# Keys and values as five full-row fp32r matmuls per product, with idle matmuls ahead of them

## The diff under test

The two layers get the same form. The context and both weights are loaded raw; ScalarE copies them to fp32r upper parts, VectorE subtracts to make lower parts. The 64 remaining feature rows are loaded twice, to both halves of the partitions: one half of `k2` or `v2` holds one part of the weight's end and the other half the other, so that each matmul uses all 128 rows. A product is then five fp32r matmuls (three of `split3`, two of the ends). TensorE first runs 28 idle matmuls on zeros, and in layer 0's table stage 14 and 8 more on expert weights. The 16 products of layer 1 all run after L660; ScalarE and VectorE share the emptying of their banks. The places of the new buffers are left out of the diff.

```diff
-        pw_k, pw_v, pw_q, pw_o = sem("wk_loaded"), sem("wv_loaded"), sem("wq_loaded"), sem("wo_loaded")
+        pw_c, pw_k, pw_k2, pw_v2, pw_v = (sem(f"{n}_loaded") for n in ("ctx", "wk", "wk_end", "wv_end", "wv"))
+        kv_hi, kv_lo = sem("kv_inputs_hi"), sem("kv_inputs_lo")
...
+        upper, lower = slice(0, DC - P), slice(DC - P, P)
...
-        KV_RANKS, KV_COUNTS, KV_SPREAD = 3, 6, 12
-        KV_IN = {-1: (12, 13), 1: (14,), 2: (15,)}
...
-                yield ctx0[:], ctxT[0:P, :], pw_k
-                yield wk_sb[0], wk[l][0:P, :], pw_k
-                yield ctx_k[1], ctxT[P:DC, :], pw_k
-                yield wk_sb[1], wk[l][P:DC, :], pw_k
-                yield wv_sb[0], wv[l][0:P, :], pw_v
-                yield ctx_v[1], ctxT[P:DC, :], pw_v
-                yield wv_sb[1], wv[l][P:DC, :], pw_v
+                yield c_raw[:, 0], ctxT[0:P, :], pw_c
+                yield c_raw[upper, 1], ctxT[P:DC, :], pw_c
+                yield c_raw[lower, 1], ctxT[P:DC, :], pw_c
+                yield k1_raw[:], wk[l][0:P, :], pw_k
+                yield k2_raw[upper], wk[l][P:DC, :], pw_k2
+                yield k2_raw[lower], wk[l][P:DC, :], pw_k2
+                yield v1_raw[:], wv[l][0:P, :], pw_v
+                yield v2_raw[upper], wv[l][P:DC, :], pw_v2
+                yield v2_raw[lower], wv[l][P:DC, :], pw_v2
                 yield wqT_sb[:], wqT[l].rearrange("(j p) d -> p j d", p=P), pw_q
...
+            def turn_over(n, w, m):
+                for _ in range(n):
+                    mm(SC[0][:], w, m, start=True, stop=True)
+            pe.wait_ge(c_set, 3)
+            turn_over(28, idle[:, 0:P], idle[:])        # idle: bf16 zeros, 512 columns
...
                         if i == 0:
-                            pe.wait_ge(pw_k, 64 * (l + 1))
+                            pe.wait_ge(kv_lo, LOWS * l + 4)
                         if i == PAIRS:
-                            pe.wait_ge(pw_v, 48 * (l + 1))
+                            pe.wait_ge(kv_lo, LOWS * (l + 1))
+                        if i >= len(KV_BANKS):
+                            kv_read(pe, l, i - len(KV_BANKS))
...
-                        for k in range(2):
-                            m = mm(kv_bank(l, i)[:, 0:BK], w[k][:, cols], c[k], start=(k == 0), stop=(k == 1))
+                        split3(ps, hi[:, cols], lo[:, cols], c_hi[:, 0], c_lo[:, 0], True, False)
+                        mm(ps, ends[:, cols], c_hi[:, 1], start=False, stop=False)
+                        m = mm(ps, ends[:, cols], c_lo[:, 1], start=False, stop=True)
                         m.then_inc(kv_mm, 1)
...
-                    if l == 0 and isinstance(s.i, int) and s.c == NT + 4:
-                        keys_and_values(1, 0, KV_RANKS)
...
                 mm(XB[:, 0:E], one_b[:], msum[:, NT % 2, :], start=True, stop=True).then_inc(cnt_d, 1)
                 if l == 0:
-                    keys_and_values(1, KV_RANKS, KV_COUNTS)
+                    pe.wait_ge(whi_d, 1)
+                    turn_over(14, W[:, 0, 0, 0:P], W[:, 0, 0, 0:F])
                 pe.wait_ge(tab_d, TAB * l + 22)
                 mm(XB[:, E:E + 3 * MT], ones[:], diag[:].rearrange("p k t -> p (k t)"), start=True, stop=True).then_inc(all_d, 1)
                 if l == 0:
-                    keys_and_values(1, KV_COUNTS, KV_SPREAD)
+                    turn_over(8, W[:, 0, 0, 0:P], W[:, 0, 0, 0:F])
+                    keys_and_values(1)
                 end_phase(pe)
...
+            def kv_inputs_high(l):                      # ScalarE
+                for landed, n, hi, raw in ((pw_c, 3, c_hi, c_raw), (pw_k, 1, k1_hi, k1_raw),
+                                           (pw_k2, 2, ends_hi[lower], k2_raw[lower]), (pw_v, 1, v1_hi, v1_raw),
+                                           (pw_v2, 2, ends_hi[upper], v2_raw[upper])):
+                    act.wait_ge(landed, 16 * n * (l + 1))
+                    f(hi[:], raw[:], ACT.Copy).then_inc(kv_hi, 1)
+            kv_inputs_high(0)
             act.wait_ge(c_load, 16 * 7)
             f(tg[:], gcol[:], ACT.Tanh).then_inc(c_tanh, 1)
...
+            def kv_inputs_low(l, which):                # VectorE
+                def low(lo, raw, hi, k):
+                    dve.wait_ge(kv_hi, HIGHS * l + k)
+                    v.tensor_tensor(lo, raw, hi.bitcast(F32), ALU.subtract).then_inc(kv_lo, 1)
+                if "context" in which:
+                    low(c_lo[:], c_raw[:], c_hi[:], 1)
+                if "keys" in which:
+                    low(k1_lo[:], k1_raw[:], k1_hi[:], 2)
+                    dve.wait_ge(pw_k2, 32 * (l + 1))
+                    v.tensor_copy(k2[upper], k2_raw[upper]).then_inc(kv_lo, 1)
+                    low(k2[lower], k2_raw[lower], ends_hi[lower], 3)
+                if "values" in which:
...
+            kv_inputs_low(0, ("context", "keys", "values"))
             dve.wait_ge(c_load, 16 * 7)
             dve.wait_ge(c_tanh, 1)
...
+                if l == 0:
+                    kv_inputs_low(1, ("context",))
                 dve.wait_ge(all_d, l + 1)
...
+                if l == 0:
+                    kv_inputs_low(1, ("keys", "values"))
                 weights_low(LO_AT[NT + 3][0])
+                if l == 0:
+                    keys_and_values(1)
                 end_phase(dve)
```

More of the change, by code:

```diff
@@ L67 @@
 CTX_OVER = 176
+HIGHS, LOWS = 5, 7
 CUT = 1408
@@ L139, in build @@
         c_tanh, c_bias = sem("tanh_done"), sem("bias_scaled")
-        pw_k, pw_v, pw_q, pw_o = sem("wk_loaded"), sem("wv_loaded"), sem("wq_loaded"), sem("wo_loaded")
+        pw_c, pw_k, pw_k2, pw_v2, pw_v = (sem(f"{n}_loaded") for n in ("ctx", "wk", "wk_end", "wv_end", "wv"))
+        pw_q, pw_o = sem("wq_loaded"), sem("wo_loaded")
+        kv_hi, kv_lo = sem("kv_inputs_hi"), sem("kv_inputs_lo")
         z_set, kz_d = sem("v_zeroed"), sem("k_placed")
@@ L174, in build, with raw_and_made @@
         sb("ahead_w", [P, past - 2 * KZ], F32, early)
[L175 to L178, removed]
+        sb("ahead_q", [P, v_at + PAIRS * BK - past], F32, early)
         wqT_sb = sb("wqT_sb", [P, PAIRS, D], F32, early)
-        ctx0 = sb("ctx0", [P, BK], F32, early)
-        ctx1 = sb("ctx1", [P, BK], F32, early)
         early.close()
-        ctx_k, ctx_v = [ctx0[:], ctx1[0:DC - P]], [ctx0[:], ctx1[DC - P:P]]
+        def raw_and_made(name, shape, on):
+            one = ExitStack()
+            raw = sb(f"{name}_raw", shape, F32, one)
+            one.close()
+            return raw, sb(f"{name}_made", shape, F32R, on)
+        WK = [P, H * HD]
+        early = ExitStack()
+        sb("ahead_l", [P, past], F32, early)
+        v1_raw, v1_lo = raw_and_made("v1", WK, early)
+        v2_raw, v2 = raw_and_made("v2", WK, early)
+        sb("ahead_k1", [P, v_at - past - 2 * H * HD], F32, early)
+        k1_raw, k1_lo = raw_and_made("k1", WK, early)
+        k1_hi = sb("k1_hi", WK, F32R, early)
+        sb("ahead_h", [P, B * 2 * NCH * D + CTX_OVER + 4 * RW - v_at - 2 * H * HD], F32, early)
+        k2_raw, k2 = raw_and_made("k2", WK, early)
+        v1_hi = sb("v1_hi", WK, F32R, early)
+        ends_hi = sb("ends_hi", WK, F32R, early)
+        c_raw, c_lo = raw_and_made("c", [P, 2, BK], early)
+        early.close()
+        early = ExitStack()
+        sb("ahead_c", [P, v_at + PAIRS * BK + PAIRS * D], F32, early)
+        c_hi = sb("c_hi", [P, 2, BK], F32R, early)
+        early.close()
+        early = ExitStack()
+        sb("ahead_i", [P, 2 * KZ + 512], F32, early)
+        idle = sb("idle", [P, 512], BF16, early)
+        early.close()
+        upper, lower = slice(0, DC - P), slice(DC - P, P)
         early = ExitStack()
@@ L348, in kv_read @@
         def kv_read(eng, l, i):
[L350 to L353, removed]
-        KV_RANKS, KV_COUNTS, KV_SPREAD = 3, 6, 12
-        KV_IN = {-1: (12, 13), 1: (14,), 2: (15,)}
+            eng.wait_ge((kv_act, kv_dve)[i % 2], l * KV // 2 + i // 2 + 1)
         def kv_bank(l, i):
-            return (MB, SC[2])[i % 2] if l == 1 and i >= KV_SPREAD else KV_BANKS[i % len(KV_BANKS)]
+            return KV_BANKS[i % len(KV_BANKS)]
         def kv_place(i):
@@ L485, in _, with split3, keys_and_values @@
             mm, turn = nc.tensor.matmul, nc.tensor.transpose
-            for l in range(LAYERS):
-                def keys_and_values(l, lo, hi):
-                    for i in range(lo, hi):
+            def turn_over(n, w, m):
[3 more added lines that the diff above has]
+            turn_over(28, idle[:, 0:P], idle[:])
+            for l in range(LAYERS):
+                def split3(ps, hi_w, lo_w, hi_m, lo_m, first, last):
+                    mm(ps, hi_w, hi_m, start=first, stop=False)
+                    mm(ps, hi_w, lo_m, start=False, stop=False)
+                    return mm(ps, lo_w, hi_m, start=False, stop=last)
+                def keys_and_values(l):
+                    for i in range(KV):
@@ L499, in keys_and_values @@
-                        w, c = (wk_sb, ctx_k) if i < PAIRS else (wv_sb, ctx_v)
```

(44 more changed lines are left out.)

## The computation

```python
q = query @ w_q                                   # [4, 1024, 256] @ [256, 1024]
k, v = context @ w_k, context @ w_v               # [4, 77, 192] @ [192, 1024], the part that changes
scores = einsum('bhqd,bhkd->bhqk', q, k) * 64 ** -0.5     # 16 heads of 64
out = einsum('bhqk,bhkd->bhqd', softmax(scores), v)
x = x + tanh(g_xattn) * (out @ w_out + b_out)
x = x + tanh(g_ffn) * experts(layernorm(x))       # top 2 of 8 experts, 256 -> 512 -> 256
```

## The kernel as it stood

| | us |
|---|---|
| time, median of 3 (lowest, highest) | 1403.43 (1401.29, 1405.72) |
| the profiled execution's own time | 1407.18 |
| its span | 1405.4 |
| TensorE busy | 1303.9 (93%) |
| VectorE busy | 1041.2 (74%) |
| ScalarE busy | 817.2 (58%) |
| TensorE busy in 10 to 50 us of the span | 40.0 of 40.0 |
| TensorE busy in 410 to 430 us (granted clock 0.78) | 11.06 of 20 |
| TensorE busy in 430 to 460 us (granted clock 0.61) | 22.98 of 30 |
| TensorE busy in 460 to 650 us (granted clock 0.94) | 188.70 of 190 |
| ScalarE, upper part of an expert's weights, 2,048 columns (at 415.14 us) | 1.90 |
| VectorE, lower part of the same, 1,408 columns (at 459.63 us) | 1.60 |

### One profiled run, no edit

The page is one execution under the profiler, slowest core; times in us unless marked ns, Lnnn a source line. Parts: engine busy times, 40 slices in busy tenths (PEclk is TensorE's granted clock), DMA queues, the critical chain, the costliest instruction groups (busy, mean ns, idle before and its releaser), DMA issues.

```text
span 1405.4 us, 35043 instructions
## 1 busy us (share of the span) xinstructions
PE 1303.9 (93%) x8422; PEld 1142.9 (81%) x8423; DVE 1041.2 (74%) x3857; ACT 817.2 (58%) x3092; POOL 557.7 (40%) x586
## 2 busy tenths in 40 slices
PE   7988999999976999999999899999998749999997
PEld 2777999999863588888888798888887639999996
DVE  0367999999995266666666699999999856666664
ACT  0337777777861366666654577777777624444442
POOL 2211344444554144444444123443435623544444
PEclk9999999999986699999999999999999879999999
DMA  4201122213454045444442011212234414544444
GB/s 122 61 8 43 50 77 77 77 60 106 147 166 130 23 71 79 76 76 74 73 82 56 19 48 64 77 59 76 77 118 143 132 62 74 80 76 78 80 73 53
DMA packets 97885, 109.84 MB, mean 78 GB/s; under 512 B 11760, under 2 KB 88816, under 8 KB 97776
## 3 DMA queue, kind: packets, MB, share of 16 engines
q1 hardware_dynamic: 71184, 72.63, 17.3%
q0 software_dynamic: 26592, 35.93, 15.3%
HBM read 61.00 MB, written 47.51 MB: 77 GB/s over the span
## 4 chain that ended last, share of the span: by engine, by line
PE 54%; DVE 29%; issue 7%; POOL 3%; DMA 3%; ACT 2%; POOLq 0%; SPq 0%; DVEq 0%; ACTq 0%
PE SC L550 8%; PE SC L552 8%; PE SC L551 8%; DVE EX L973 7%; PE PT L696 4%; DVE nmx L929 4%; PE SC L502 3%; DVE PTl L919 3%; PE SC L542 3%; PE MB L550 2%; PE MB L551 2%; PE MB L552 2%; DVE xn L1025 2%; POOL rstd L1336 2%; DMA x_between<-yt,spot 2%
## 5 line engine op out<-in xcount | busy, mean ns | idle before, releaser
L783 ACT ACTIVATE EX<-SC,nmx 128x77 f32<-128x77 f32 x1024 | 319.4, 346 | 53.5 <-DVE nmx L929 53.3
L783 ACT ACTIVATION_READ_ACCUMULATOR EX<-SC,nmx 128x1 f32 x1024 | 233.2, 228 | 0.0
L550 PE MATMUL YB<-VW,PTh 128*128 128x256 f32 x640 | 201.6, 315 | 3.8 <-DVE PTl L919 1.6
L551 PE MATMUL YB<-VW,PTh 128*128 128x256 f32 x640 | 184.8, 289 | 0.0
L552 PE MATMUL YB<-VW,PTl 128*128 128x256 f32 x640 | 184.5, 288 | 0.0
L1389 POOL DMA_INDIRECT out<-yt,spot x71 | 110.1, 1550 | 150.1 <-DMA out<-yt,spot 89.7
L1389 POOL DMA_INDIRECT x_between<-yt,spot x71 | 110.1, 1550 | 143.0 <-DMA x_between<-yt,spot 103.6
L1344 POOL DMA_INDIRECT expert_rows_in<-xn,slot x128 | 139.7, 1091 | 65.7 <-DVE xn L1083 36.7
L771 ACT ACTIVATE PTh<-PT 128x512 fp32r<-128x512 f32 (+1 forms) x192 | 102.7, 545 | 88.9 <-PE PT L566 88.9
L1336 POOL TENSOR_TENSOR rstd<-vre,neghalf 128x1 f32<-128x1 f32 x64 | 35.1, 549 | 291.0 <-DVE vre L1073 291.0
L550 PE MATMUL SC<-A,xTh 128*128 128x462 f32 (+1 forms) x384 | 141.4, 368 | 6.7 <-DVE xTl L1045 4.7
(11 more groups left out here) (221 smaller groups left out, 3626.0 us busy)
## 6 DMA issues: line engine op xcount, KB each, us to landing
xgt<-expert_rows_in SPq DMA_DIRECT2D x142, 132.0 KB, 2.5
Wraw<-in_up SPq DMA_DIRECT2D x16, 512.0 KB, 4.8
Wraw<-in_dn SPq DMA_DIRECT2D x16, 512.0 KB, 5.7
xin<-in_x SPq DMA_DIRECT2D x32, 128.0 KB, 2.1
xr<-in_x SPq DMA_DIRECT2D x32, 128.0 KB, 2.4
x_between<-x SPq DMA_DIRECT2D x32, 128.0 KB, 2.4
xin<-x_between SPq DMA_DIRECT2D x32, 128.0 KB, 2.1
xr<-x_between SPq DMA_DIRECT2D x32, 128.0 KB, 2.4
```

Of the source, the lines that this page charges most:

```text
L550: mm(ps, hi_w, hi_m, start=first, stop=False)
L551: mm(ps, hi_w, lo_m, start=False, stop=False)
L783: m = f(EX[:, q, h * NKEY:(h + 1) * NKEY], SC[g][:, k:k + NKEY], ACT.Exp, bias=nmx[:, q, h:h + 1], accum_out=esum[:, q, h:h + 1])
```

## Forecast, written ahead of the run

TensorE was taken to bound both changed stretches: 25 us from the opening plus 22 us from the middle and experts made 47 us, less 2 us for hand-overs, giving 1358 us, range 1347 to 1375 us.

## Timing with the edit

Change in run time: -3.0%.

The kernel after takes 1361.72 us (median of 4, 1358.32 to 1367.0) against 1404.12 us: ratio 0.9703, 95% interval 0.9668 to 0.9739, or 42.4 us less. The profiled execution took 1358.32 us, the fastest of the four, with a span of 1356.6 us; so its span is 48.8 us under that of before, more than the medians differ.

What follows compares the result with a forecast made beforehand.

Steps and rivals of the forecast that it cites:

- The failed step: Both layers' key and value products: four fp32 instructions cost 2.65 us a product, five fp32r ones 0.70 us.
- The opening: Layer 0's keys and values, from the start: the next stage starts near 25 to 26 us, 25 us earlier.
- The middle: Between layer 0's attention and experts: counts near 440 us, tables end near 448 us, experts at 464 us, 11 us earlier.
- Products out of the expert tiles: Layer 0's experts: four products taken out save 10.6 us, less little, as TensorE is 99% busy there.
- 1 to 2 us of clock: Part of the 22 us forecast for layer 0's middle and experts: 1 to 2 us gained by the clock.
- The way to a slower kernel: Both stretches: idle matmuls fail to hold the clock, extra work and bank waits eat both gains; at most 1409 us; slower 0.02.

## Review

### Why the prediction was right, and for which wrong reason

The forecast was 1358 us, 1347 to 1375 us, faster; the kernel took 1361.7 us. Time and direction were right. The reason given for the size wasn't.

**The main cause: the full rows.** Keys and values are 16 products a layer over 192 features, of which the kernel before reads 128 rows of the array and then 64. With its products left in fp32, no idle matmul and nothing moved, but the last 64 rows of features filled up with zeros to 128, the kernel before takes 1360.0 instead of 1405.2 us (ratio 0.9679, 0.9657 to 0.9701), as much as the whole change gives (0.9703, 0.9668 to 0.9739). Conversely the kernel after with its two end matmuls on 64 rows takes 1396.2 us, though all else of the change but the lower part of those last rows is in it. Two things come with the rows. Before, TensorE was busy for all of the 20 us from 450 to 470 us at a granted clock of 0.50; with full rows the same fp32 products, started at the half clock at 9.5 us, ran at the full clock from 14.5 us on. And a chunk at the full clock takes 0.52 us with full rows and 0.71 us where 128 and 64 rows alternate; the views show its weight load start only with its own matmul then, and ahead of it with full rows. The Trainium skill, in TensorE: Matmul & The Clock Gate, section What's actually happening, has the gate follow how busy TensorE has been recently. By the profile's busy time the trace doesn't agree (10.00 of 10 us busy at 0.50 in the 64-row form). The same page of the Trainium skill, Part 3, section The mechanism, says in one line that weight loads overlap with running matmuls only when the row groups differ. By that line the traces disagree: full-row loads, all on the same rows, ran ahead, and those that alternated with 64 rows didn't.

Why the 64-row form stays at the half clock isn't shown. The profile's ends of matmuls are modelled, and at the half clock a product of the 64-row form takes 2.65 us where the full-row form takes 2.06: the clock may follow the rows at work or these 0.59 us of switching. Every run here changed both together.

**The failed step: the price of a product was put down to its number format.** The prediction took 2.65 us for four fp32 instructions as the price of the form, against 0.70 us for five in fp32r. 0.71 us was measured, so the sum held. But fp32 costs 1.04 us at full rows and full clock, 1.43 us at full clock with 64-row ends, and 2.65 us only at the half clock. Of the 1.94 us that a product lost, 1.22 us are the clock, 0.39 us the switches and 0.33 us the format, taken in that order. In the opening even that last part is lost: the stage after the products starts at 29.40 us with the change and at 29.66 us with fp32 and zeros, as the upper and lower parts have to be made first (first product at 13.57 instead of 9.47 us) and the banks then wait for the constants. The trace of the kernel before had attention's 0.14 us an instruction and a stretch at granted clock 0.61, and the prediction didn't ask at which level the 2.65 us stood.

**The opening, 25 us forecast.** The stage behind the products came 21.7 us earlier. The prediction let six products fill the six free banks, then had ScalarE and VectorE start to empty them when the constants have arrived, 1.5 us later than before. The ten last products took 7.25 us, 7 expected. The size that was off is the constants: they arrived 4.9 us later, behind two more transfers (3.3 us later in the run of the kernel after without idle matmuls), and the six full banks waited for them until 20.4 us. The stage itself then gained 3.7 us more (53.3 to 49.6 us up to the first attention tile), where about 2 were expected from its first sixteen instructions (4.47 to 2.36 us).

**The middle, 11 us forecast.** From the first attention tile to the first expert tile it takes 357.1 instead of 370.4 us, 13.3 less. The forecast was that the count of tokens per expert, no longer behind three products, comes earlier; it does, 333.3 instead of 345.2 us after the first attention tile. But the moved products alone buy nothing: in fp32 with full rows, moving the first six behind the tables made the counts 6.5 us earlier and the total 1360.6 instead of 1360.0 us. With the rows filled up alone this stretch takes 353.6 us, less than with the whole change.

**Products out of the expert tiles, 10.6 us and 1 to 2 us of clock forecast.** The prediction counted the four products among the expert tiles at 2.65 us each. From the first expert tile to the next layer's preparation the time fell by 5.9 us, from 262.5 to 256.6. That term was too large. The argument was that TensorE is 99% busy there; but the last two of the four products ran at the full clock in the kernel before (1.3 us each, 7.8 us for the four), as its timeline shows:

```profile
477.74 1.39 PE L502 MATMUL SC<-ctx,wv_sb 128*128 128x308 f32 x2
479.06 1.39 PE L502 MATMUL SC<-ctx,w 64*128 64x308 f32 x2
...
483.28 0.68 PE L502 MATMUL MB<-ctx,wv_sb 128*128 128x308 f32 x2
483.90 0.78 PE L502 MATMUL MB<-ctx,w 64*128 64x308 f32 x2
```

And the first tiles without them leave TensorE idle for 3.1 of 14 us (436 to 450 us), time that the products had filled. With full rows and zeros, all four products still there, the stretch takes 257.9 us: by this comparison taking them out is worth 1.3 us of the 5.9.

**The way to a slower kernel** was that the idle matmuls fail to hold the clock. They did fail in the opening: TensorE waited 3.4 us behind them, and the first products ran at the half clock again until 16.8 us. It cost little, since full rows bring the clock back by themselves: with no idle matmuls at all the kernel takes 1365.5 us, and the stage behind the products starts at 27.9 us. In the kernel before, whose products stay at the half clock, 28 idle matmuls with no gap behind them took 20 us off (1384.8 us).

The sum of the stretches named is 44.6 us, of the 48.8 us by which the two profiled spans differ; the rest lies in layer 1, which no run here took apart. The medians differ by 42.4 us: the profiled run of the kernel after was its fastest, 3.4 us under its median, and that of the kernel before lay 3.1 us above its own. That the total came so near is in part luck: the middle gave 2.3 us more than forecast, the expert tiles some 6 us less, and layer 1's 4.2 us between the profiled runs had no term.

### What to carry to other kernels

When TensorE is busy without a gap and its instructions are twice as long as like ones elsewhere in the same trace, look at how many rows they read: filling a 64-row chunk up with zeros to 128 rows took two small fills and one more tile here and gave 3.2%, as much as a new number format with twelve copies and subtractions a layer and 50 idle matmuls in all. What idle matmuls are worth depends on the wait behind them and on the work: behind a wait of 3.4 us full-row products started at the half clock, behind 2.3 us at the full one, fp32r products with 64-row ends entered at it behind 2.3 us and lost it, and fp32 products with 64-row chunks kept it where no gap stood behind the idle matmuls. Where the work reads full rows, it needs them little (3.8 us between the medians here, with intervals that overlap). Before a product's price goes into a sum, find the clock at which it was paid, by the instructions' own pace where the record of the clock starts late.

### What the runs showed of the hardware that was not expected

- TensorE stayed at the half clock under uninterrupted work: 20 us at 10.00 of 10 us busy and granted clock 0.50, with fp32r products of which two of five instructions read 64 rows; likewise the fp32 products of the kernel before.
- The same fp32 products with 64-row chunks held the full clock for 22 us once they entered at it without a gap (0.71 us a chunk from 10.2 to 32 us, 1.32 us in the kernel before). So they don't by themselves lower the clock; they fail to raise it. A wait of 2.28 us and then fp32r products with 64-row ends lost it after 2.6 us of products, a wait of 2.27 us and then the full-row products didn't. Whether the rows at work or the time lost in switches decides, isn't settled here.
- Changing between 128-row and 64-row instructions costs time beyond the columns: 0.71 against 0.52 us a chunk at the full clock, 1.32 against 1.03 us at the half one.
- The granted clock that the profile shows for the first 50 us of the kernel before, 1.00, isn't the clock of that stretch: the instructions there ran at half the pace (1.32 us a chunk, as between 450 and 470 us at 0.50).
